# Projection of two tiles at a time by seven quarter-block products in place of eight

## What was changed

Tiles are taken in pairs (36 pairs); pairs 0 to 3 are projected as before. For the others the 256 output channels x 512 inputs of the weights and the 512 inputs x 1,024 tokens are seen as 2 x 2 blocks, and the four output blocks come from seven products (Strassen's scheme), each of two k-tiles and three passes, 42 matmuls of 512 columns in all. GpSimd forms four combinations of each pair's weights (`combine`) and once, early, combinations of the tokens: three new ones, and a fourth that is written over the first quarter of `h`. All are split into high and low parts. Sums are kept by accumulating in PSUM, by two copies of ScalarE (`keep_p5`, `seed_late`) and by two additions of VectorE (`add_fourth`, `add_early`). TensorE's other work stands in four slots A to D between the products. Low parts are written in place of the raw weights, several buffers are shared or resized, and the order of work on all engines and in the DMA queue is laid out by pairs. The gate of the last half group is projected inside the loop, and nine instead of five weight tiles of the last layer are loaded ahead of the wait for the last prefix.

```diff
+FAST = 4
+QUARTER = 2 * P
+A12, A11, A22, S3, S1, S2, S4 = range(7)
...
+def bank_of(k):
+    if k < 2 * FAST:
+        return k % 2
+    return (k // 2 - FAST + 1 + k % 2) % 2
...
+def turns(j, slot):
+    if j == 1:
+        return {"C": [0], "D": [1]}.get(slot, [])
+    if j > 1 and slot == "A":
+        return [2 * j - 2]
+    return [2 * j - 1] if j > 1 and slot == ("B" if j >= FAST else "C") else []
+def jobs(j, slot):
+    i, phase = j // DUO_PERIOD, j % DUO_PERIOD
+    h, p, g = 4 * i, 8 * i, 2 * i
+    table = {
+        0: {"B": [("yt", h - 2)] + [("c", 0)] * (j == 0), "C": [("diag", h - 1)], "D": [("prefix", p - 2)]},
+        1: {"C": [("out", h - 2)], "D": [("prefix", p - 1)]},
+        2: {"B": [("yt", h - 1)], "C": [("gate", h)], "D": [("prefix", p)]},
+        3: {"B": [("out", h - 1)], "C": [("diag", h)], "D": [("prefix", p + 1)]},
+        4: {"B": [("yt", h), ("c", g + 1)], "C": [("gate", h + 1)], "D": [("prefix", p + 2)]},
+        5: {"B": [("out", h)], "C": [("diag", h + 1)], "D": [("prefix", p + 3)]},
+        6: {"B": [("yt", h + 1)], "C": [("gate", h + 2)], "D": [("out", h + 1)]},
+        7: {"C": [("diag", h + 2)], "D": [("prefix", p + 4)]},
+        8: {"B": [("c", g + 2)], "C": [("gate", h + 3)], "D": [("prefix", p + 5)]},
+    }
+    return [(kind, n) for kind, n in table[phase].get(slot, []) if n >= 0 and (kind != "c" or n < GROUPS)]
...
+GATE_SPLITS = {1: 0, 3: 1, 5: 2, 7: 3}
+OUT_SPLITS = {2: -1, 4: 0, 6: 1, 8: 2}
+SPANS = {2: 0, 4: 1, 6: 2, 8: 3}
+DECAYS = {3: 0, 5: 1, 7: 2, 0: -1}
+GATED = {0: -2, 2: -1, 4: 0, 6: 1}
+ROOTS = {3: -1, 7: 1}
+SUMS = {4: -1, 8: 1}
...
+        w_raw = sb("w_raw", [P, 2, 2 * K_TILES * P], F32, landing)
+        s_raw = sb("s_raw", [P, 2, 4 * QUARTER], F32, landing)
+        landing.close()
+        w_lo = sb("w_lo", [P, 2, 2 * K_TILES * P], F32R)
+        s_lo = sb("s_lo", [P, 2, 4 * QUARTER], F32R)
+        w_hi = sb("w_hi", [P, 2, 7 * QUARTER], F32R)
+        s5 = sb("s5", [P, HALF])
...
+        def banks(j):
+            first, second = proj[bank_of(2 * j)], proj[bank_of(2 * j + 1)]
+            return second[:, later], first[:, early], first[:, later], second[:, early]
...
+            def combine(j):
+                n, raw, mixed = j - FAST, w_raw[:, j % 2, :], s_raw[:, j % 2, :]
+                for k in (2 * j, 2 * j + 1):
+                    pool.wait_ge(raw_loaded[k % RAW_SLOTS], 16 * (k // RAW_SLOTS + 1))
+                pool.wait_ge(tile_done, 2 * j - 3)
+                nc.gpsimd.tensor_tensor(mixed[:, 0:512].rearrange("p (a b) -> p a b", a=2),
+                                        raw[:, 768:1024].unsqueeze(1).to_broadcast([P, 2, QUARTER]),
+                                        raw[:, 256:768].rearrange("p (a b) -> p a b", a=2), ALU.subtract).then_inc(comb_step, 1)
+                pool.wait_ge(comb_step, 2 * n + 1)
+                nc.gpsimd.tensor_tensor(mixed[:, 512:768], raw[:, 256:512], mixed[:, 256:512], ALU.subtract).then_inc(comb_step, 1)
+                pool.wait_ge(comb_step, 2 * n + 2)
+                nc.gpsimd.tensor_tensor(mixed[:, 768:1024], raw[:, 0:256], mixed[:, 512:768], ALU.subtract).then_inc(comb_ready, 1)
+            def quarters_lo(j):
+                pool.wait_ge(comb_ready, j - FAST + 1)
+                pool.wait_ge(whi_ready, 2 * j + 1)
+                nc.gpsimd.tensor_tensor(w_lo[:, j % 2, 0:768], w_raw[:, j % 2, 0:768], w_hi[:, j % 2, 0:768].bitcast(F32),
+                                        ALU.subtract).then_inc(wlo_ready, 1)
+                pool.wait_ge(whi_ready, 2 * j + 2)
+                nc.gpsimd.tensor_tensor(s_lo[:, j % 2, :], s_raw[:, j % 2, :], w_hi[:, j % 2, 768:].bitcast(F32),
+                                        ALU.subtract).then_inc(wlo_ready, 1)
...
+            def last_token_sums():
+                pool.wait_ge(tile_done, 2 * FAST)
+                dst = h_f[:, low, early]
+                token_sum(10, dst, h_hi[:, high, later].bitcast(F32), t_hi[:, 1, :, :].bitcast(F32), ALU.subtract)
+                token_sum(11, dst, dst, h_lo[:, high, later].bitcast(F32), ALU.add)
+                token_sum(12, dst, dst, t_lo[:, 1, :, :].bitcast(F32), ALU.subtract)
+                pool.wait_ge(thi_ready, 4)
+                token_sum(13, h_lo[:, low, early], dst, h_hi[:, low, early].bitcast(F32), ALU.subtract)
...
+            for j in range(DUOS):
+                for k in (2 * j, 2 * j + 1):
+                    if 3 <= k + 2 < 2 * FAST:
+                        split_lo(k + 2)
+                    if k == 1:
+                        suffix_sums()
+                tile_hidden_lo(2 * j - 3)
+                for h in half_of(j, GATED):
                     gated(h)
...
+                if j == FAST:
+                    last_token_sums()
+                if FAST <= j + 1 < DUOS:
+                    combine(j + 1)
+                tile_hidden_lo(2 * j - 2)
+                if FAST <= j + 1 < DUOS:
+                    quarters_lo(j + 1)
+                for h in half_of(j, GATE_SPLITS):
+                    for t in range(4 * h, 4 * h + 4):
+                        gate_lo(t)
+                for h in half_of(j, OUT_SPLITS):
                     if h < H1:
...
+                        for t in range(4 * h, 4 * h + 4):
+                            split_out_lo(t)
...
+            def quarters_hi(j):
+                for k in (2 * j, 2 * j + 1):
+                    act.wait_ge(raw_loaded[k % RAW_SLOTS], 16 * (k // RAW_SLOTS + 1))
+                act.wait_ge(tile_done, 2 * j - 2)
+                nc.scalar.activation(w_hi[:, j % 2, 0:768], w_raw[:, j % 2, 0:768], ACT.Copy).then_inc(whi_ready, 1)
+                act.wait_ge(comb_ready, j - FAST + 1)
+                nc.scalar.activation(w_hi[:, j % 2, 768:], s_raw[:, j % 2, :], ACT.Copy).then_inc(whi_ready, 1)
...
+            def keep_p5(j):
+                act.wait_ge(p5_done, j - FAST + 1)
+                if j > FAST:
+                    act.wait_ge(c22_ready, j - FAST)
+                nc.scalar.activation(s5[:, :], banks(j)[3], ACT.Copy).then_inc(s5_ready, 1)
+            def seed_late(j):
+                act.wait_ge(p1_done, j - FAST + 1)
+                act.wait_ge(conv_ready, last_in_bank(2 * j) + 1)
+                nc.scalar.activation(banks(j)[2], banks(j)[0], ACT.Copy).then_inc(late_seeded, 1)
...
+            for j in range(FAST, DUOS):
+                if j > FAST:
+                    first_tap(2 * j - 1)
+                    silu(2 * j - 2)
+                weight_splits(j)
+                keep_p5(j)
+                seed_late(j)
+                silu(2 * j - 1)
+                behind(j - 1, "C")
+                for h in half_of(j, DECAYS):
                     decays(h)
...
+                tile_high(2 * j - 2)
+                if j == FAST:
+                    token_hi(3)
+                behind(j, "B")
+                if j + 1 < DUOS:
+                    quarters_hi(j + 1)
+                tile_high(2 * j - 1)
+                c_silus(j)
...
+            def add_fourth(j):
+                late_b, early_a = banks(j)[0:2]
+                dve.wait_ge(p6_done, j - FAST + 1)
+                dve.wait_ge(s5_ready, j - FAST + 1)
+                dve.wait_ge(conv_ready, last_in_bank(2 * j) + 1)
+                nc.vector.tensor_tensor(early_a, late_b, s5[:, :], ALU.add).then_inc(u4_ready, 1)
+            def add_early(j):
+                late_b, early_b = banks(j)[0], banks(j)[3]
+                dve.wait_ge(p7_done, j - FAST + 1)
+                nc.vector.tensor_tensor(early_b, late_b, s5[:, :], ALU.add).then_inc(c22_ready, 1)
...
+            for j in range(FAST, DUOS):
+                if j > FAST:
+                    taps(2 * j - 1)
+                behind(j - 1, "C")
+                behind(j - 1, "D")
+                tile_features(2 * j - 2)
+                add_fourth(j)
+                for h in half_of(j, DECAYS):
+                    mixes(h)
+                tile_features(2 * j - 1)
+                add_early(j)
+                behind(j, "B")
...
+            def product(j, dst, n, tokens, start):
+                for i in range(2):
+                    for a, b in ((0, 0), (0, 1), (1, 0)):
+                        ins = nc.tensor.matmul(dst, (quarter_hi, quarter_lo)[a](j, n, i), tokens[b](i), start=start and i + a + b == 0,
+                                               stop=i + a == 2, skip_group_check=True)
+                return ins
...
+            def first_products(j):
+                late_b, _early_a, _late_a, early_b = banks(j)
+                pe.wait_ge(wlo_ready, 2 * j + 2)
+                pe.wait_ge(conv_ready, last_in_bank(2 * j + 1) + 1)
+                product(j, late_b, A11, h_block(0, later), True).then_inc(p1_done, 1)
+                if j == FAST:
+                    pe.wait_ge(t_step, 10)
+                product(j, early_b, S1, t_block(0), True).then_inc(p5_done, 1)
+            def second_products(j):
+                late_b, _early_a, late_a, _early_b = banks(j)
```

(171 more changed lines are left out.)

464 lines of the change are left out of this document (211 added, 253 removed).

## What the kernel has to compute

```python
h = x * rsqrt(mean(x * x, -1) + EPS) * norm_w           # x: 1024 x 512
proj = einsum('bsd,od->bso', h, in_proj_w)              # gate 8192, hid 8192, B 1024, C 1024, dt 128
hBC = silu(causal_conv(hBC, conv_w, conv_b))            # 4 taps along the tokens
M = einsum('bcihn,bcjhn->bcijh', Ch, Bh) * L            # within a chunk of 128 tokens
Y_diag = einsum('bcijh,bcjhp->bcihp', M, hc)
states = einsum('bclhn,bhcl,bclhp->bchpn', Bh, decay_states, hc)
Y_off = einsum('bclhn,bchpn,bhcl->bclhp', Ch, prev_states, exp(A_cs))
yg = (Y_diag + Y_off + Dp * hid) * silu(gate)
y = grouped_rms_norm(yg) * gnorm_w
x = layernorm(x + (x + einsum('bsd,od->bso', y, out_proj_w)))
x = layernorm(x + ffn(x))                               # integer weights, 512 -> 1376 -> 512
```

## Baseline

| | us |
|---|---|
| measured, median of 3 | 765.86 (764.54 to 765.93) |
| profiled execution, its own time | 766.57 |
| profiled execution, span of the slowest core | 764.8 |
| TensorE matmuls, weight loads busy | 745.0, 640.8 |
| VectorE, ScalarE, GpSimd busy | 516.3, 499.3, 454.7 |
| chain that ended last: share of TensorE, of the projection's matmuls | 82%, 48% |

### Profiler output for the unedited kernel

The page is one execution under the profiler, slowest core; times in us unless marked ns, Lnnn a source line. Parts: engine busy times, 40 slices in busy tenths (PEclk is TensorE's granted clock), DMA queues, the critical chain, the costliest instruction groups (busy, mean ns, idle before and its releaser), DMA issues.

```text
span 764.8 us, 12062 instructions; the slowest of 8 cores (758.8 to 764.8 us)
## 1 busy us (share of the span) xinstructions
PE 745.0 (97%) x4348; PEld 640.8 (84%) x4348; DVE 516.3 (68%) x762; ACT 499.3 (65%) x805; POOL 454.7 (59%) x327
## 2 busy tenths in 40 slices
PE   7999999999999999999999999999999999999897
PEld 6778888888888889888888888889888888878785
DVE  3688667667765776667765877676765876578633
ACT  5857667584848567484948567584939567675541
POOL 3333866576854866575845776675936776467600
PEclk8999999999999999999999999999999999999999
DMA  8331143424252134324252234324252224223940
GB/s 243 94 89 53 22 117 101 107 84 123 64 145 69 33 106 117 90 83 125 83 125 70 59 80 129 78 84 124 84 124 84 60 66 127 68 60 120 283 172 15
DMA packets 36571, 75.69 MB, mean 99 GB/s; under 512 B 4512, under 2 KB 5024, under 8 KB 36512
## 3 DMA queue, kind: packets, MB, share of 16 engines
q1 hardware_dynamic: 36512, 74.92, 34.6%
HBM read 74.57 MB, written 0.33 MB: 98 GB/s over the span
## 4 chain that ended last, share of the span: by engine, by line
PE 82%; issue 6%; ACT 5%; DVE 4%; DMA 2%; SPq 0%; POOL 0%; POOLq 0%; ACTq 0%; DVEq 0%
PE proj L1257 48%; PE misc L1257 14%; PE turn L1374 7%; PE misc L1395 3%; PE turn L1372 2%; DVE conv L977 2%; DMA f_raw<-w_ffn 2%; PE misc L1424 2%; PE misc L1426 2%; PE misc L1425 2%; ACT decay L762 1%; PE misc L1345 1%; PE misc L1403 1%; DMA xs<-x 1%; ACT conv L720 1%
## 5 line engine op out<-in xcount | busy, mean ns | idle before, releaser
L977 DVE SCALAR_TENSOR_TENSOR conv<-proj,par,conv 128x1023 f32<-128x1023 f32 (+2 forms) x216 | 276.6, 1281 | 108.3 <-ACT conv L720 103.2
L1257 PE MATMUL proj<-h_hi,w_hi 128*128 128x512 f32 x584 | 235.6, 403 | 2.1 <-DVE conv L977 2.1
L535 POOL TENSOR_TENSOR w_lo<-w_raw,w_hi 128x512 fp32r<-128x512 f32 x72 | 100.0, 1389 | 229.1 <-ACT w_hi L664 229.1
L1257 PE MATMUL proj<-h_hi,w_lo 128*128 128x512 f32 x584 | 230.8, 395 | 0.0
L1257 PE MATMUL proj<-h_lo,w_hi 128*128 128x512 f32 x584 | 230.8, 395 | 0.0
L720 ACT ACTIVATE conv<-proj,par 128x1024 f32<-128x1024 f32 x72 | 86.7, 1204 | 119.2 <-PE proj L1257 119.2
L562 POOL TENSOR_TENSOR hs_lo<-hs_f,hs_hi 128x896 fp32r<-128x896 f32 x63 | 134.0, 2128 | 5.9 <-ACT hs_hi L754 5.9
L1257 PEld LDWEIGHTS proj<-h_hi,w_lo 128*128 128x128 f32 x584 | 109.6, 188 | 26.3
L1257 PEld LDWEIGHTS proj<-h_hi,w_hi 128*128 128x128 f32 x584 | 109.9, 188 | 25.3 <-issue 3.3
L1257 PEld LDWEIGHTS proj<-h_lo,w_hi 128*128 128x128 f32 x584 | 109.9, 188 | 22.6 <-DVE h_lo L943 0.4
L726 ACT ACTIVATE conv<-conv 128x1024 f32<-128x1024 f32 x72 | 76.3, 1060 | 69.0 <-DVE conv L977 68.8
(11 more groups left out here) (190 smaller groups left out, 1132.8 us busy)
## 6 DMA issues: line engine op xcount, KB each, us to landing
w_raw<-in_w SPq DMA_DIRECT2D x72, 256.0 KB, 4.8
g_raw<-in_w SPq DMA_DIRECT2D x64, 256.0 KB, 5.2
wo_raw<-out_w SPq DMA_DIRECT2D x58, 256.0 KB, 2.9
f_raw<-w_ffn SPq DMA_DIRECT2D x11, 768.0 KB, 14.1
decay<-cs_rows SPq DMA_DIRECT2D x16, 512.0 KB, 7.1
xs<-x SPq DMA_DIRECT2D x4, 512.0 KB, 7.4
w_c<-in_w SPq DMA_DIRECT2D x8, 256.0 KB, 4.7
w_raw<-out_w SPq DMA_DIRECT2D x4, 256.0 KB, 8.0
```

Source lines behind the costliest of these rows:

```text
L535: nc.gpsimd.tensor_tensor(flat(w_lo[:, n % SPLIT_SLOTS, :, :]), w_raw[:, n % RAW_SLOTS, :], flat(w_hi[:, n % SPLIT_SLOTS, :, :]).bitcast(F ...
L977: nc.vector.scalar_tensor_tensor(dst[:, back:], src[:, 0:TOKENS - back], tap_col(g, ct, TAPS - 1 - back), dst[:, back:], ALU.mult, ALU.add)\
L1257: ins = nc.tensor.matmul(out_ap, lhs[a](i), rhs[b](i), start=j == 0, stop=j == len(products) - 1)
```

## Measured

Slower: a run takes 11.1% more time than it did.

The changed kernel takes 851.05 us (848.07 to 851.48) against 765.86 before: 1.111 times, 95% interval 1.1075 to 1.1145. The profiled execution took 850.7 us and spans 849.0 us on its slowest core. Some executions (one of five without the token sums, two of four of the last experiment, some of the kernel before) were disturbed, with the cores of one die slower at a lower clock; only the undisturbed ones are used.

A forecast was written before the change was run, and what follows sets the result against it. TensorE was taken to bound the streaming part: 765.9 us less 44.8 us of matmuls gives 721 us, and 10 us for new waits, GpSimd lumps and token sums gives 731 us, range 720 to 752.

The forecast's parts named there:

- The sum of the matmuls: TensorE, pairs 4 to 35: 42 projection matmuls per pair in place of 48, at 0.233 us each, remove 44.8 us.
- The load of the other engines: Per pair of 17.5 us: GpSimd 16.8 to 17.4 us, VectorE 14.5, ScalarE 14.3; VectorE and ScalarE fit, GpSimd practically fills it.
- the term for new waits: Tenths of a microsecond of waiting per pair, lumps in GpSimd's work and early token sums: 10 us together.
- the chain that was priced: Second group of products waits for first tap, three taps and a copy: 5.7 us against some 6 us of TensorE work.
- GpSimd's 35 us of token sums: At the start, token sums give GpSimd some 35 us early; their cost lies within the 10 us for new waits.
- The way to the other side: GpSimd, filled up, delivers each pair's low parts late: period 19.2 us, 776 us in all; chance of slower 0.09.

The follow-up runs named there:

- the last experiment: Against the changed kernel with the spans behind the first tap (824.1 us), two ScalarE copies and two VectorE additions between products left out: 797.4 and 798.5 us.

## Looking back

### Why the prediction was wrong

The forecast was 731 us, between 720 and 752, with 0.88 on faster; the kernel takes 851.

**The main cause.** The kernel went from one bound by TensorE to one in which TensorE waits for a chain on ScalarE and VectorE and, at the start, for GpSimd. Its waits from 60 us on rose from 8.3 to 99.8 us and its slow starts (matmuls that follow one another at more than their usual distance) from 2.4 to 38.3 us, against 44.8 us of matmuls saved. Of these, 26.9 us hang on one place in ScalarE's program: the change had put eight small operations (2.45 us, the spans) ahead of the first tap, which stood ahead of them before; with nothing left out and only these put behind the first tap again the kernel took 824.1 us. 27.8 us are the token sums (823.3 us without them). Leaving out the copies and additions between the products on top of the moved spans took the time from 824.1 to 798 us, another 26. The new order of work by itself, with eight products, costs 26.4 us (792.7 against 766.4): waits and slow starts grew by 15 us up to pair 5 and by 7.5 us behind pair 35.

**What was right.** The sum of the matmuls: 192 fewer, and their spacing of 0.233 us still holds wherever TensorE doesn't wait and has its full clock (477.63 to 477.86). The load of the other engines: in steady state GpSimd was put at 16.8 to 17.4 us per pair and works 16.4 (490.55 us in 30 pairs); VectorE was put at 14.5 and works 14.5; ScalarE 14.3 and 14.6. All of it would fit a period of 17.5 us. The period is 20.1.

**The step that failed: the term for new waits.** A few tenths of a microsecond per pair, lumps in GpSimd's work and the token sums were put at 10 us together. It was 130 us (851.1 - 721.1). Three errors are in it.

The first is the chain that was priced. The forecast looked at the second group of products (taps of the pair's last tile, then a copy: 5.7 us against some 6 of TensorE's work) and found it just held. That wait came (24 times, 12.0 us in 30 pairs), at the size of the few tenths given. But the forecast did not look at the first product of a pair, which waits until the taps have read the first tile of the pair before, since it writes the same PSUM bank. In the same 30 pairs it took 21.0 us. Most of its price was to be had from the trace before (spans 2.44 us, first tap 1.2, taps 3 x 1.28) and from the new order; in pair 20 spans, the splits of weights and a high part, all ahead of the first tap, put it 3.7 us behind the tile. 3.7 + 1.2 + 3.9 = 8.8 us, against 6.7 of TensorE's work in such a pair (gate 2.9, six matmuls 1.4, prefix 2.4).

With 12 matmuls in place of six there are 8.1 us, and with eight products the waits there were nearly gone (0.5 us in nine pairs). Taking six matmuls out thus took the cover off the chain, and the wider splits of weights made it 0.6 us longer: with seven products and no combinations, copies or additions the kernel took 794.7 us, with eight 792.7, and 42 us of matmuls in 30 pairs brought 2.2. Of the rest, 21.8 us came back as waits at first products and 10.4 us at the output projection, for low parts of its weights that GpSimd delivers later.

The second is the start. GpSimd's 35 us of token sums were counted as work that mostly fits. But ScalarE's program has the first token split ahead of activations that TensorE needs, and ScalarE idled 9.31 us on it. The Trainium skill (PSUM — Partial Sum Buffer, Engine vs sequencer instructions) calls the queues of ScalarE, VectorE and GpSimd "strict FIFO"; the trace agrees, since in those 9.31 us nothing that stood behind overtook. Work on an engine with room to spare is not free when another engine stands in line for it.

The third is that the forecast had full clock throughout. Where TensorE was kept waiting the granted clock fell: from 114.9 us, within a wait of 4.70 us, it is 0.5, the 1.2 GHz level, through another wait of 6.76 us and up to 132 us, and matmuls start 0.43 us apart; in the start as a whole it is 0.73. The slow starts are over a quarter of all that TensorE lost, but waits are behind only a part of them: about 17 us fall where the clock was 0.5, and about 14 where it was 0.81 on this core, as from 159 to 242 us, with TensorE busy nearly without a break.

**The way to the other side was the wrong one.** It had GpSimd delivering low parts late with a period of 19.2 us, 776 us. With 2.75 us per pair taken off GpSimd the kernel took 838.6 us and nine pairs took as long as ever (179.6 and 178.6 us); TensorE waits for it only in the output projection (11 us in 30 pairs) and at the start. GpSimd is the busiest helper, at 82% from 260 to 360 us; the limit was a chain over two engines busy 72 and 73%.

**What stays open.** Without the token sums 25 of the 52 us that are lost up to pair 5 stay, and no run shows what makes them. The 15 us that the new order costs at the start with eight products are in part located (4.8 us for the product that waits for `decay`, 3.1 for low parts, a granted clock of 0.92) but no run changed the order there. How the loss at the first products divides between the missing matmuls and the wider splits is read from the traces alone. The runs overlap and are not additive: the three parts and the combinations of weights (12.5 us) add up to 93 us, and with 792.7 - 44.8 that makes 841, not 851.

### What to carry to other kernels

When work is taken from the engine that bounds a kernel, list each wait that this work was covering, and for each the whole chain behind it in the programs of the other engines, including what merely stands ahead in their order; compare it with what is left as cover, pair by pair, and not with busy shares. Here, with none of the scheme's sums in the kernel, 1.4 us less cover per pair and a chain 0.6 us longer at that crossing gave back as waiting half of what the matmuls had saved (21.8 of 42 us in 30 pairs), and the wider splits on GpSimd and slow starts gave back nearly all the rest. Before a faster algorithm is built in, a run that has its order but the old arithmetic, and one that has its matmul count and none of its extras, tell within two runs which half is worth mending.

### What the runs showed of the hardware that was not expected

Between the two known spacings there was a third. In the timeline of the changed kernel, at a granted clock of 0.5 and at one of 0.81:
```profile
128.00 0.63 PE L1519 MATMUL proj<-t_hi,s_lo 128*128 128x512 f32 x1
128.42 0.63 PE L1519 MATMUL proj<-t_hi,w_hi 128*128 128x512 f32 x1
...
170.24 0.43 PE L1519 MATMUL proj<-t_hi,s_lo 128*128 128x512 f32 x1
170.50 0.43 PE L1519 MATMUL proj<-t_hi,w_hi 128*128 128x512 f32 x1
```
The spacing is 0.42 to 0.43 us in the first, 0.26 in the second, and 0.233 at full clock. The stretch at 0.81 was seen on this core from 159 to 242 us (and in parts before it), though TensorE was busy nearly without a break in it; core 0, on the other die, had full clock there. The mean clock of cores 4 to 7 was 0.930 to 0.931 and of cores 0 to 3 0.957 to 0.959, and the spans of cores 4 to 7 were longer, by 5.4 us in the median. The Trainium skill (TensorE: Matmul & The Clock Gate, Seeing it yourself) describes a limit on peak current that takes a whole die to 13/16 of the clock. The value and the whole die agree with the trace; the kernel before, with TensorE busy for 97% of the span, did not show it in the execution profiled here and had full clock from 15 to 728 us.

The lower clock cost less than the slower matmuls alone. On core 6 slow starts add up to some 9 us more than on core 0, but waits to 6.5 us less (99.8 against 106.3 us), as if slower matmuls covered more of the chains on the other engines. The execution in which every core had a mean clock of 0.95 to 0.96 took 848.07 us and the other three 850.7 to 851.5, so up to 3 us of the differences to 851 us above may be this. None of the profiled executions of the experiments shows 0.81.

A matmul that ends a wait costs more than its place: its successor starts 0.31 us later (477.32 to 477.63), in place of 0.23. With 18 waits at first products and 24 at second ones in 30 pairs this is small but steady.
